# Top two gates by VectorE's sort of eight and match replacement, and most weight roundings ahead of the exponentials, in an attention and mixture-of-experts kernel

## The chip, the cores and the metric

The kernel runs on all 8 cores of one Trainium2 chip. Each core takes 2 of the 16 sequences and the cores do not talk to each other. The metric is the device time in microseconds (us) of the slowest core.

## The reference, cut to what matters

One layer: attention with relative positions and 16 heads of width 8, residual and layer norm, then a mixture of 8 experts of which each token takes the two with the largest gate, residual and layer norm.

```python
x = layernorm(x + attention(x))                       # 16 sequences, 256 tokens, D = 128
gate_scores = softmax(x @ Wg + bg)                    # E = 8 experts
topk_scores, topk_idx = top_k(gate_scores, 2)
h = relu(einsum('bnd,edf->ebnf', x, W1) + b1)         # F = 512
eo = einsum('ebnf,efd->ebnd', h, W2) + b2
x = layernorm(x + sum(topk_scores[..., None] * gathered(eo, topk_idx)))
```

## The kernel before

Every engine has its own instruction list, written by hand, and semaphores tie the lists together. There are two stages.

**Attention** runs 16 steps `s`. In a step TensorE adds content scores (`content`, L403) and relative scores (`relative`, L420), and between them turns the probabilities of step s-2 (`turn_probs`, L435). VectorE takes row maxima (`row_maxima`, L797), ScalarE takes exponentials (`take_exps`, L967), and both copy the turned probabilities (`copy_turned`, L700 and L944). The stationary operand of the content scores, `key_rows`, is spread by GpSimd (`spread_keys`, L276) at every even step for the two steps after next; the one of the relative scores, `rel_rows`, by VectorE (L672). Content scores of step s wait for the exponentials of s-2; turned probabilities for both copies of the step before.

Beside this the expert weights are split into a rounded high part and a rest: ScalarE rounds (`round_weights`, L955), GpSimd subtracts (L343). 16 blocks of 128x512 (`k` = 0 to 15, first all of W1, then W2) pass through 8 buffers `raw`; the load of block k (SyncE, L316) waits until GpSimd is done with block k-8. The table `WEIGHTS_AT` says in which step the blocks stand. On ScalarE they stand behind the step's exponentials, but in step 14, where block 15 stands ahead of them. On GpSimd they stand behind the spread of the same step, and each waits for its rounding, so the next spread stands behind them too.

Late in the attention the first half of the tokens gets its residual and norm: `add_residual(0)` (L740) in step 11, the root on ScalarE (`take_root(1)`, L976), `normalise` (L731) in step 12, `turn_tokens(0)` (L470) at the end of step 13.

**Experts** run 64 chunks `n` (2 halves of 256 tokens, 8 experts, 4 chunks each). For each, TensorE does three matmuls of `hidden` (L583 to L585) and, 6 chunks later, three of `expert_out` (L597, L598, L600); ScalarE takes the relu (L1041), VectorE the high part (L849), GpSimd the low part (L297), which VectorE takes for one chunk in four. Per expert, TensorE turns the output (`turn_expert`, L607) after VectorE has added the expert before it, times its gate, into `x_sb` (`add_expert`, L861).

The gates of a half are made by VectorE in stages of `gates(half, stage)`: 0 shifts the logits, 1 scales the exponentials, 2 picks the largest (`top(half, 0)`, six operations), 3 the second (`top(half, 1)`, five), 4 masks (two, L788 and L789). `AT_GATES` says behind which chunk a stage stands; stages 1 and 2 of half 0 stand in attention step 15. All of these 13 operations work on 128x16 elements, and each waits for the one before it (`link`).

Of the kernel before, what the change touches and what calls it, by code (L numbers as in the profile page):

```python
# [14 lines left out]
P = 128  # L15
# [42 lines left out]
SMALL = 3 * E + E * FC  # L58
# [11 lines left out]
LOW_BY_DVE = 4  # L70


def attention_moe_kernel(nc, w_tok, wT, queries_in, table_in, later_in, small_in, bg, W1, W2, out):
    with ExitStack() as whole:
# [29 lines left out]
        wg_sb, order, b2_sb, b1_sb = small[:, 0:E], small[:, E:2 * E], small[:, 2 * E:3 * E], small[:, 3 * E:]  # L104
# [31 lines left out]
        gate = alloc("gate", [P, PASSES, NB, E])  # L136
        red = alloc("red", [P, NB])
        rest = alloc("rest", [P, NB, E])
        place = alloc("place", [P, NB, E])
        picked = alloc("picked", [P, 2, NB, E])  # L140
# [71 lines left out]
        exp_gates = sem("exp_gates")  # L212

# [17 lines left out]
        AT_GATES = {7: (0, 3), 8: (0, 4), 28: (1, 0), 31: (1, 1), 34: (1, 2), 38: (1, 3), 42: (1, 4)}  # L231
# [5 lines left out]
        def scores_at(s):  # L237
# [8 lines left out]
        WEIGHTS_AT = {2: (0,), 4: (1,), 5: (2,), 6: (3,), 7: (4, 5), 8: (6,), 9: (7, 8), 10: (9,), 11: (10, 11),  # L246
                      12: (12,), 13: (13, 14), 14: (15,)}
# [52 lines left out]
        with nc.Block() as block:  # L300
# [23 lines left out]
            def _(pool):  # L324
                nc.gpsimd.memset(eps[:], EPS).then_inc(eps_set, 1)
                nc.gpsimd.memset(table[:, 1:], 0.0).then_inc(table_zeroed, 1)
# [5 lines left out]
                for s in range(STEPS - 1):  # L332
# [7 lines left out]
                    for k in WEIGHTS_AT.get(s, ()):  # L340
                        pool.wait_ge(w_high, k + 1)
                        (high, low), e = weight_parts(k)
                        nc.gpsimd.tensor_tensor(low[:, e, :], raw[:, k % RAW, :], high[:, e, :].bitcast(F32),  # L343
                                                ALU.subtract).then_inc(w_low, 1)
# [291 lines left out]
            def _(dve):  # L636
# [116 lines left out]
                def top(half, n):  # L753

                    source = rest[:] if n else gate[:, half]
                    link(nc.vector.tensor_reduce(red[:], source, axis=AX.X, op=ALU.max))
                    link(nc.vector.tensor_tensor(place[:], source, per_token(red[:]), ALU.is_equal))
                    link(nc.vector.scalar_tensor_tensor(place[:], place[:], -float(E),
                                                        order[:].unsqueeze(1).to_broadcast([P, NB, E]), ALU.mult,
                                                        ALU.add))  # L760
                    link(nc.vector.tensor_reduce(red[:], place[:], axis=AX.X, op=ALU.min))
                    link(nc.vector.tensor_tensor(picked[:, n], place[:], per_token(red[:]), ALU.is_equal))
                    if n == 0:
                        link(nc.vector.scalar_tensor_tensor(rest[:], picked[:, 0], -2.0, gate[:, half], ALU.mult,
                                                            ALU.add))

                def gates(half, stage):
# [10 lines left out]
                    if stage == 1:  # L778
                        dve.wait_ge(exp_gates, half + 1)
                        link(nc.vector.tensor_reduce(red[:], gate[:, half], axis=AX.X, op=ALU.add))  # L780
                        link(nc.vector.reciprocal(red[:], red[:]))
                        link(nc.vector.tensor_tensor(gate[:, half], gate[:, half], per_token(red[:]), ALU.mult))
                    if stage == 2:
                        top(half, 0)
                    if stage == 3:
                        top(half, 1)
                    if stage == 4:
# [109 lines left out]
            def _(act):  # L897
# [89 lines left out]
                for s in range(STEPS - 1):  # L987
# [16 lines left out]
                    if s == STEPS - 2:  # L1004
                        for k in WEIGHTS_AT[s]:
                            round_weights(k)
# [108 lines left out]
```

## Time and profile before

| what | us |
|---|---|
| three runs | 164.65, 165.05, 149.66 (median 164.65) |
| the profiled execution | 149.81 |
| its span, slowest core (all: 147.0 to 148.0) | 148.0 |
| TensorE, weight loads aside | 137.9 busy (93%) |
| VectorE | 108.9 busy (74%) |
| ScalarE | 99.0 busy (67%) |
| GpSimd | 75.7 busy (51%) |

The span reaches from the first to the last instruction of the slowest core. Busy time of TensorE is modelled, so short pauses of it do not all show as idle time; the starts of its matmuls do show them. In the profile PE is TensorE, DVE VectorE, ACT ScalarE, POOL GpSimd.

### The profile page before, as it was taken

To read this page: it belongs to the slowest core of one execution; us is meant where nothing else is said; L and a number is where in the kernel's file an instruction comes from. 1 tells how busy PE (TensorE), PEld (TensorE's weight loads), DVE (VectorE), ACT (ScalarE), POOL (GpSimd) and SP (SyncE) were. 2 spreads that over 40 slices of the span, in tenths; PEclk is the share of its full clock that TensorE was granted. 3 is DMA by queue.
4 is the path that set the end of the run, shared out by engine and by line. 5 is a ranking of instruction groups with operands and counts; after the bars stand their busy time and mean duration, and the time that the engine had idled before them with its cause. 6 is when DMAs were issued, how large, how long until landed. Compare 5 with 4: busy or idle time off the path is not lost.

```text
span 148.0 us, 5069 instructions; the slowest of 8 cores (147.0 to 148.0 us)
## 1 busy us (share of the span) xinstructions
PE 137.9 (93%) x2088; PEld 121.3 (82%) x2088; DVE 108.9 (74%) x252; ACT 99.0 (67%) x229; POOL 75.7 (51%) x79
## 2 busy tenths in 40 slices
PE   7999999999999979998899999999999998999940
PEld 7465779688888969897799898999989987999920
DVE  0097988675275670777947799998988999999952
ACT  4178987966746667469966595688769665786510
POOL 8100540443353795736839016466876456866720
PEclk9999999999999999999999999999999999999995
DMA  4897000020220242200000000000000000001001
GB/s 143 192 276 259 22 0 4 9 69 0 75 75 27 66 124 75 78 0 4 0 4 4 0 0 4 9 0 0 2 4 0 0 0 0 4 0 40 0 0 35
DMA packets 7335, 5.95 MB, mean 40 GB/s; under 512 B 656, under 2 KB 6032, under 8 KB 7312
## 3 DMA queue, kind: packets, MB, share of 16 engines
q1 hardware_dynamic: 7024, 5.24, 12.2%
q10 hardware_dynamic: 288, 0.39, 1.1%
q8 instruction: 16, 0.26, 0.8%
q14 instruction: 7, 0.06, 0.1%
HBM read 5.37 MB, written 0.26 MB: 38 GB/s over the span
## 4 chain that ended last, share of the span: by engine, by line
PE 63%; DVE 18%; issue 9%; POOL 4%; ACT 3%; DVEq 0%; ACTq 0%
PE ps L420 17%; PE ps L403 10%; PE ps L435 8%; DVE h_high L849 6%; PE ps L451 5%; DVE x_sb L861 4%; PE ps L359 3%; PE ps L488 3%; PE ps L583 2%; PE ps L584 2%; PE ps L585 2%; PE ps L600 2%; POOL key_rows L276 2%; PE ps L597 2%; PE ps L598 2%
## 5 line engine op out<-in xcount | busy, mean ns | idle before, releaser
L297 POOL TENSOR_TENSOR h_low<-h_full,h_high 128x256 fp32r<-128x256 f32 x48 | 35.8, 765 | 24.3 <-DVE h_high L849 24.3
L1041 ACT ACTIVATE h_full<-ps,small 128x256 f32<-128x256 f32 x64 | 29.1, 477 | 13.7 <-PE ps L585 9.7
L967 ACT ACTIVATE probs<-ps,neg_max 128x256 f32<-128x256 f32 x64 | 25.1, 477 | 15.9 <-DVE neg_max L797 15.9
L420 PE MATMUL ps<-table,rel_rows 128*32 128x194 f32 (+59 forms) x1024 | 31.9, 275 | 0.0
L420 PEld LDWEIGHTS ps<-table,rel_rows 128*32 128x32 f32 x1024 | 24.9, 110 | 5.8 <-issue 1.8
L797 DVE TENSOR_REDUCE neg_max<-ps 128x4 f32<-128x1024 f32 x15 | 18.3, 1223 | 10.8 <-PE ps L420 10.7
L276 POOL TENSOR_TENSOR key_rows<-q_key,first_in 128x1024 fp32r<-128x1024 f32 x7 | 16.2, 2314 | 15.1 <-DVE q_key L655 15.1
L849 DVE CAST h_high<-h_full 128x256 fp32r<-128x256 f32 x64 | 21.3, 359 | 2.0 <-ACT h_full L1041 1.7
L403 PE MATMUL ps<-keys,key_rows 128*128 128x256 f32 x128 | 19.4, 294 | 0.8 <-POOL key_rows L276 0.8
L403 PEld LDWEIGHTS ps<-keys,key_rows 128*128 128x128 f32 x128 | 16.3, 189 | 4.1 <-issue 3.8
L343 POOL TENSOR_TENSOR w1l<-raw,w1h 128x512 fp32r<-128x512 f32 x8 | 10.2, 1281 | 18.3 <-ACT w1h L955 18.3
L583 PE MATMUL ps<-xh,w1h 128*128 128x256 f32 x64 | 19.2, 301 | 0.0
L597 PE MATMUL ps<-h_high,w2h 128*128 128x256 f32 x64 | 18.5, 289 | 0.0
L600 PE MATMUL ps<-h_low,w2h 128*128 128x256 f32 x64 | 18.2, 284 | 0.3 <-POOL h_low L297 0.3
L585 PE MATMUL ps<-xh,w1l 128*128 128x256 f32 x64 | 18.0, 282 | 0.0
L584 PE MATMUL ps<-xl,w1h 128*128 128x256 f32 x64 | 18.0, 281 | 0.0
L598 PE MATMUL ps<-h_high,w2l 128*128 128x256 f32 x64 | 17.9, 280 | 0.0
L700 DVE COPY probsT<-ps 128x512 f32<-128x512 f32 x17 | 11.5, 683 | 8.2 <-PE ps L451 6.4
L435 PE MATMUL ps<-later,probs 128*128 128x128 f32 x128 | 16.6, 273 | 0.6 <-issue 0.6
L435 PEld LDWEIGHTS ps<-later,probs 128*128 128x128 f32 x128 | 14.3, 141 | 1.0 <-issue 0.8
L343 POOL TENSOR_TENSOR w2l<-raw,w2h 128x512 fp32r<-128x512 f32 x8 | 10.1, 1285 | 7.7 <-ACT w2h L955 7.7
L600 PEld LDWEIGHTS ps<-h_low,w2h 128*128 128x128 f32 x64 | 12.1, 188 | 0.6 <-POOL h_low L297 0.5
(91 smaller groups left out, 237.2 us busy)
## 6 DMA issues: line engine op xcount, KB each, us to landing
raw<-W_dram SPq DMA_DIRECT2D x16, 256.0 KB, 6.1
table_sb<-table_in_dram SPq DMA_DIRECT2D x1, 320.5 KB, 6.5
wT_sb<-wT_dram ACTq DMA_DIRECT2D x1, 256.0 KB, 3.4
wtok_sb<-w_tok_dram SPq DMA_DIRECT2D x1, 256.0 KB, 7.8
out_dram<-out_sb SPq DMA_DIRECT2D x2, 128.0 KB, 2.1
first_in<-queries_in_dram SPq DMA_DIRECT2D x1, 152.0 KB, 3.2
later<-later_in_dram ACTq DMA_DIRECT2D x1, 128.0 KB, 6.8
small<-small_in_dram SPq DMA_DIRECT2D x1, 28.0 KB, 5.5
```

The lines of the kernel that those rows point to most:

```text
L297: return engine.tensor_tensor(h_low[:, n % HBUF, :], h_full[:, n % FBUF, :], h_high[:, n % HBUF, :].bitcast(F32), ALU.subtract)
L403: nc.tensor.matmul(ps[:, bank, cols], rows.rearrange("p i h b -> p (i h b)"), keys[:, sg, k, :], start=k == 0 and t % 2 == 0, stop=False)
L420: last = nc.tensor.matmul(ps[g * STRIP:g * STRIP + n * SR, bank, cols.start + j0:cols.start + j1], lhs, table[:, sg, window:window + j1 - ...
L435: last = nc.tensor.transpose(ps[:, T_BANK + jh, t * P:(t + 1) * P], probs[:, e % 2, t, jh * P:(jh + 1) * P], ident)
L583: nc.tensor.matmul(o, w1h[:, e, part], xh[:, half, :], start=True, stop=False)
L584: nc.tensor.matmul(o, w1h[:, e, part], xl[:, half, :], start=False, stop=False)
L585: nc.tensor.matmul(o, w1l[:, e, part], xh[:, half, :], start=False, stop=True).then_inc(h_done, 1)
L597: nc.tensor.matmul(o, high, h_high[:, m % HBUF, :], start=c == 0, stop=False)
L600: nc.tensor.matmul(o, high, h_low[:, m % HBUF, :], start=False, stop=c == FC - 1).then_inc(h_used, 1)
L849: nc.vector.tensor_copy(h_high[:, n % HBUF, :], h_full[:, n % FBUF, :]).then_inc(h_high_done, 1)
L967: last = nc.scalar.activation(probs[:, s % 2, t, :], ps[:, bank, cols], ACT.Exp, bias=neg_max[:, s % 2, t:t + 1], scale=1.0)
L1041: nc.scalar.activation(h_full[:, n % FBUF, :], ps[:, h_bank(n), 0:PTOK], ACT.Relu, bias=b1_sb[:, n % CHUNKS:n % CHUNKS + 1], scale=1.0).th ...
```

## The change

Stages 2 to 4 of the gates become two. Stage 2 sorts: `max` puts the 8 gates of a token in falling order, once for each of the two sequences, and a copy takes the first two into `taken`, whose other six places hold -1. Stage 3 runs `match_replace` on the gates, which puts 0 in place of those that equal one of `taken`, once per sequence, and subtracts that from the gates, so that only the two largest stay. `gate` and `rest` get six more columns of -1 for the six idle places of `taken` to meet. Two small memsets on GpSimd fill them at the start. The tensor `order` goes, and with it a column block of the small input. Ties of gates are told apart by place, as before.

`WEIGHTS_AT` becomes two tables with the same 16 blocks in the same order: 9 stand ahead of their step's exponentials on ScalarE, 7 behind. Nearly all come in an earlier place than before.

```diff
-        AT_GATES = {7: (0, 3), 8: (0, 4), 28: (1, 0), 31: (1, 1), 34: (1, 2), 38: (1, 3), 42: (1, 4)}
+        AT_GATES = {7: (0, 3), 28: (1, 0), 31: (1, 1), 34: (1, 2), 38: (1, 3)}
...
-        WEIGHTS_AT = {2: (0,), 4: (1,), 5: (2,), 6: (3,), 7: (4, 5), 8: (6,), 9: (7, 8), 10: (9,), 11: (10, 11),
-                      12: (12,), 13: (13, 14), 14: (15,)}
+        AHEAD_OF_EXPS = {4: 1, 6: 4, 7: 6, 8: 7, 9: 9, 10: 10, 11: 12, 13: 14, 14: 15}
+        BEHIND_EXPS = {2: 0, 4: 2, 5: 3, 6: 5, 8: 8, 10: 11, 12: 13}
...
                 nc.gpsimd.memset(eps[:], EPS).then_inc(eps_set, 1)
+                nc.gpsimd.memset(gate[:, :, :, E:], -1.0).then_inc(fill_set, 1)
+                nc.gpsimd.memset(taken[:, :, TOP_K:], -1.0).then_inc(fill_set, 1)
...
-                    for k in WEIGHTS_AT.get(s, ()):
-                        pool.wait_ge(w_high, k + 1)
-                        (high, low), e = weight_parts(k)
-                        nc.gpsimd.tensor_tensor(low[:, e, :], raw[:, k % RAW, :], high[:, e, :].bitcast(F32),
-                                                ALU.subtract).then_inc(w_low, 1)
+                    for weights in AHEAD_OF_EXPS, BEHIND_EXPS:
+                        if s in weights:
+                            k = weights[s]
+                            pool.wait_ge(w_high, k + 1)
+                            (high, low), e = weight_parts(k)
+                            nc.gpsimd.tensor_tensor(low[:, e, :], raw[:, k % RAW, :], high[:, e, :].bitcast(F32),
+                                                    ALU.subtract).then_inc(w_low, 1)
...
+                def sort_gates(half):
+
+                    for b in range(NB):
+                        last = nc.vector.max(largest[:, b], gate[:, half, b, 0:E])
+                    link(last)
+                    dve.wait_ge(fill_set, 2)
+                    link(nc.vector.tensor_copy(taken[:, :, 0:TOP_K], largest[:, :, 0:TOP_K]))
+
+                def keep_largest(half):
+
+                    for b in range(NB):
+                        last = nc.vector.match_replace(rest[:, b], taken[:, b], gate[:, half, b], 0.0)
+                    link(last)
+                    link(nc.vector.tensor_tensor(gate[:, half, :, 0:E], gate[:, half, :, 0:E], rest[:, :, 0:E],
+                                                 ALU.subtract))
...
                     if stage == 2:
-                        top(half, 0)
+                        sort_gates(half)
                     if stage == 3:
-                        top(half, 1)
-                    if stage == 4:
-                        link(nc.vector.tensor_tensor(place[:], picked[:, 0], picked[:, 1], ALU.add))
-                        link(nc.vector.tensor_tensor(gate[:, half], gate[:, half], place[:], ALU.mult))
+                        keep_largest(half)
...
-                    if s == STEPS - 2:
-                        for k in WEIGHTS_AT[s]:
-                            round_weights(k)
+                    if s in AHEAD_OF_EXPS:
+                        round_weights(AHEAD_OF_EXPS[s])
                     take_exps(s)
...
-                    if s < STEPS - 2:
-                        for k in WEIGHTS_AT.get(s, ()):
-                            round_weights(k)
+                    if s in BEHIND_EXPS:
+                        round_weights(BEHIND_EXPS[s])
```

ScalarE in attention steps 10 to 12, before: `probs` rows are a step's four exponentials, `w2h` rows are roundings, `root` is the root of the first norm.

```order
L967 ACTIVATE probs<-ps,neg_max 128x256 x4
L955 CAST w2h<-raw 128x512
L944 COPY probsT<-ps 128x8x64
L967 ACTIVATE probs<-ps,neg_max 128x256 x4
L955 CAST w2h<-raw 128x512 x2
L976 ACT_TABLE_LOAD
L976 ACTIVATE root<-mv,eps 128x2
L944 COPY probsT<-ps 128x8x64
```

The same place now.

```order
L962 CAST w2h<-raw 128x512
L974 ACTIVATE probs<-ps,neg_max 128x256 x4
L962 CAST w2h<-raw 128x512
L951 COPY probsT<-ps 128x8x64
L962 CAST w2h<-raw 128x512
L974 ACTIVATE probs<-ps,neg_max 128x256 x4
L983 ACT_TABLE_LOAD
L983 ACTIVATE root<-mv,eps 128x2
L951 COPY probsT<-ps 128x8x64
```

The two roundings that stood between the exponentials of step 11 and the table load of the root are gone from there; blocks 10 to 12 are rounded ahead of the exponentials of step 10, behind them, and ahead of those of step 11.

VectorE in the experts stage, where half 1's gates stand, before: `red`, `place`, `picked` and `rest` are small tiles of the gates.

```order
L756 TENSOR_REDUCE red<-gate 128x2
L757 TENSOR_TENSOR place<-gate,red 128x16
L758 SCALAR_TENSOR_TENSOR place<-place,small 128x16
L761 TENSOR_REDUCE red<-place 128x2
L762 TENSOR_TENSOR picked<-place,red 128x16
L764 SCALAR_TENSOR_TENSOR rest<-picked,gate 128x16
L849 CAST h_high<-h_full 128x256 x2
L861 SCALAR_TENSOR_TENSOR x_sb<-ps,gate,x_sb 128x128 x2
```

The same place now, with the stage behind it, which had five operations and then two.

```order
L763 MAX largest<-gate 128x8 x2
L766 COPY taken<-largest 128x2x2
L856 CAST h_high<-h_full 128x256 x2
L868 SCALAR_TENSOR_TENSOR x_sb<-ps,gate,x_sb 128x128 x2
L856 CAST h_high<-h_full 128x256
L300 TENSOR_TENSOR h_low<-h_full,h_high 128x256
L856 CAST h_high<-h_full 128x256
L771 MATCH_REPLACE rest<-taken,gate 128x14 x2
L773 TENSOR_TENSOR gate<-gate,rest 128x2x8
```

Six rows ahead of a pair of high parts have become two rows of three operations; the additions to `x_sb` and the high parts between the stages stand as before.

## Rows read from the trace of the kernel before

**Rows 1.** Timeline of TensorE, attention: start us, us, operation, [idle before <-releaser].
```profile
54.76 1.19 PE L403 MATMUL ps<-keys,key_rows 128*128 128x256 f32 x8 [0.82 <-POOL key_rows L276]
...
64.79 1.19 PE L403 MATMUL ps<-keys,key_rows 128*128 128x256 f32 x8
65.83 1.03 PE L435 MATMUL ps<-later,probs 128*128 128x128 f32 x8
...
68.69 1.22 PE L403 MATMUL ps<-keys,key_rows 128*128 128x256 f32 x8
70.55 1.06 PE L435 MATMUL ps<-later,probs 128*128 128x128 f32 x8 [0.65 <-issue]
...
73.82 0.44 PE L470 MATMUL ps<-later,x_sb 128*128 128x128 f32 x2 [0.25 <-DVE x_sb L731]
...
84.91 1.04 PE L435 MATMUL ps<-later,probs 128*128 128x128 f32 x8
```

**Rows 2.** Timeline of GpSimd, attention, the spreads and what stands ahead of them.
```profile
49.12 2.52 POOL L343 TENSOR_TENSOR w1l<-raw,w1h 128x512 fp32r<-128x512 f32 x2 [2.63 <-ACT w1h L955]
51.60 3.01 POOL L276 TENSOR_TENSOR key_rows<-q_key,first_in 128x1024 fp32r<-128x1024 f32 x1
...
59.89 2.04 POOL L276 TENSOR_TENSOR key_rows<-q_key,first_in 128x1024 fp32r<-128x1024 f32 x1
...
70.41 3.01 POOL L276 TENSOR_TENSOR key_rows<-q_key,first_in 128x1024 fp32r<-128x1024 f32 x1
```

**Rows 3.** Timeline of ScalarE, attention steps 11 and 12.
```profile
65.78 1.57 ACT L967 ACTIVATE probs<-ps,neg_max 128x256 f32<-128x256 f32 x4 [1.42 <-DVE neg_max L797]
67.22 1.15 ACT L955 CAST w2h<-raw 128x512 fp32r<-128x512 f32 x2
...
69.89 0.56 ACT L944 COPY probsT<-ps 128x512 f32<-128x512 f32 x1
```

**Rows 4.** Waits up to 85 us: who waited for whom, us in total, times, longest.
```profile
ACT probs L967 <- DVE neg_max L797: 15.9, 12, 2.0
```

**Rows 5.** Timeline of VectorE, first norm and last step of the attention.
```profile
71.64 2.12 DVE L731 TENSOR_SCALAR x_sb<-attn,mv,rstd 128x128 f32<-128x128 f32 x2
...
85.98 1.29 DVE L700 COPY probsT<-ps 128x512 f32<-128x512 f32 x2
```

**Rows 6.** Timeline of VectorE, half 1's gates, stages 2 to 4.
```profile
116.55 0.17 DVE L756 TENSOR_REDUCE red<-gate 128x2 f32<-128x16 f32 x1
116.75 0.74 DVE L757 TENSOR_TENSOR place<-gate,red 128x16 f32<-128x16 f32 x1
...
118.36 0.49 DVE L849 CAST h_high<-h_full 128x256 fp32r<-128x256 f32 x2
...
120.60 0.16 DVE L756 TENSOR_REDUCE red<-rest 128x2 f32<-128x16 f32 x1
...
122.19 0.49 DVE L849 CAST h_high<-h_full 128x256 fp32r<-128x256 f32 x2
...
124.64 0.73 DVE L789 TENSOR_TENSOR gate<-gate,place 128x16 f32<-128x16 f32 x1
```

**Rows 7.** Timeline of GpSimd, the low part beside stage 2.
```profile
116.71 0.74 POOL L297 TENSOR_TENSOR h_low<-h_full,h_high 128x256 fp32r<-128x256 f32 x1 [0.89 <-DVE h_high L849]
```

**Rows 8.** Timeline of TensorE, three turned experts of half 1.
```profile
115.92 0.29 PE L600 MATMUL ps<-h_low,w2h 128*128 128x256 f32 x1
116.05 0.38 PE L607 MATMUL ps<-later,y_sb 128*128 128x128 f32 x2
...
118.98 0.28 PE L600 MATMUL ps<-h_low,w2h 128*128 128x256 f32 x1
119.52 0.41 PE L607 MATMUL ps<-later,y_sb 128*128 128x128 f32 x2 [0.26 <-DVE x_sb L861]
...
122.49 0.28 PE L600 MATMUL ps<-h_low,w2h 128*128 128x256 f32 x1
123.35 0.41 PE L607 MATMUL ps<-later,y_sb 128*128 128x128 f32 x2 [0.58 <-DVE x_sb L861]
```

More of the change, by code:

```diff
@@ L57 @@
 FIRST_IN = 2 * P + 2 * SG + SR + STRIP
[L58 removed]
+SMALL = 2 * E + E * FC
 PASSES = TILES // NB
@@ L103, in attention_moe_kernel @@
         small = alloc("small", [P, SMALL])
-        wg_sb, order, b2_sb, b1_sb = small[:, 0:E], small[:, E:2 * E], small[:, 2 * E:3 * E], small[:, 3 * E:]
+        wg_sb, b2_sb, b1_sb = small[:, 0:E], small[:, E:2 * E], small[:, 2 * E:]
         bg_sb = alloc("bg_sb", [P, E])
@@ L135, in attention_moe_kernel @@
         logit = alloc("logit", [P, PASSES, NB, E])
-        gate = alloc("gate", [P, PASSES, NB, E])
+        gate = alloc("gate", [P, PASSES, NB, E + FILL])
         red = alloc("red", [P, NB])
-        rest = alloc("rest", [P, NB, E])
-        place = alloc("place", [P, NB, E])
-        picked = alloc("picked", [P, 2, NB, E])
+        rest = alloc("rest", [P, NB, E + FILL])
+        largest = alloc("largest", [P, NB, SORTED])
+        taken = alloc("taken", [P, NB, SORTED])
         h_full = alloc("h_full", [P, FBUF, PTOK])
@@ L751, in per_token @@
                     return row.unsqueeze(2).to_broadcast([P, NB, E])
[L753 to L765, printed above, removed]
+                def sort_gates(half):
[10 more added lines that the diff above has]
+                                                 ALU.subtract))
                 def gates(half, stage):
@@ L983, in gate_exps @@
                     act.wait_ge(shifted, half + 1)
-                    nc.scalar.activation(gate[:, half], logit[:, half], ACT.Exp).then_inc(exp_gates, 1)
+                    nc.scalar.activation(gate[:, half, :, 0:E], logit[:, half], ACT.Exp).then_inc(exp_gates, 1)
                 LAST_PART = STEPS - PART_STEPS
@@ L1085 @@
     rel_mask = np.repeat((own_query[:, :, None] & own_head[:, None, :])[..., None], NB, axis=3) * np.float32(SCALE)
-    order = np.tile(np.arange(E, 2 * E, dtype=np.float32), (P, 1))
     b1T, b2T = np.asarray(L0_ffn_b1).reshape(CHUNKS, P).T, np.asarray(L0_ffn_b2).T
@@ L1093 @@
         "later_in": np.concatenate([np.asarray(L0_attn_Wv).T, np.eye(P, dtype=np.float32)], axis=1),
-        "small_in": np.concatenate([np.asarray(L0_ffn_Wg), order, b2T, b1T], axis=1),
+        "small_in": np.concatenate([np.asarray(L0_ffn_Wg), b2T, b1T], axis=1),
         "bg": np.asarray(L0_ffn_bg),
```

8 lines of the change are left out of this document (6 added, 2 removed).

## The prediction

> **What bounds the kernel now.** I read the page's busy shares first, then the timeline of TensorE from 12 us on, looking for places where a matmul starts later than the one before it allows, and then, at each such place, the timeline of the engine that ends the wait. The reader is to see that TensorE paces the whole program: outside a few places its matmuls follow each other without a break, so the end moves only by what these places give back. Two groups of them have to do with this change.
>
> In the attention there are three. The content scores of step 10 wait 0.82 us for GpSimd's spread of `key_rows` [rows 1]. The turned probabilities of step 13 start 1.86 us after the content scores of that step (68.69 to 70.55), where a step without a wait takes 1.04 (64.79 to 65.83): 0.82 us lost, of which the bracket shows 0.65 as idle [rows 1]. And `turn_tokens(0)` waits 0.25 us for VectorE's `x_sb` [rows 1]. Together 1.89 us.
>
> In the second half of the experts there are two. A turned expert starts 0.13 us after the matmul ahead of it when nothing is late (115.92 to 116.05), but 0.54 and 0.86 us after it at 119.52 and 123.35, each time for VectorE's `x_sb` [rows 8]: 0.41 and 0.73 us lost, 1.14 together. Both follow right behind stages 2 and 3 of half 1's gates [rows 6].
>
> **The change part by part: the roundings.** *Step 10.* GpSimd ran the lows of blocks 4 and 5 for 2.52 us from 49.12, because their roundings stood behind the exponentials of step 7, and only then the spread, which took 3.01 us instead of 2.04 and ended at 54.6 [rows 2]. Now only block 6 belongs to step 7, ahead of its exponentials. Its low can start earlier than 49.12 by those exponentials (1.57 us, as at 65.78 [rows 3]) and one rounding (0.58), near 47.0; it needs 2.52/2 = 1.26 us, so the spread starts near 48.3 and ends near 50.3. The matmul wants it at 53.9. The whole 0.82 us goes, and nothing else is late there, since what is left is waited for only later in the step.
>
> *Step 13.* What TensorE waited for is ScalarE's copy of turned probabilities at 69.89, which ended at 70.45 [rows 1, 3]. Ahead of it stand the exponentials of step 11, two roundings (1.15 us), a table load and the root [rows 3]. The two roundings leave that place: the copy can end 1.15 us earlier, at 69.3, if the root's input is there. TensorE wants it at 68.69 + 1.04 = 69.73. The margin is 0.4 us, and one thing eats from it: GpSimd now subtracts block 12 while VectorE adds the residual (two inputs in SBUF), and VectorE is held until GpSimd is done, as the 128x16 operation of 0.74 us beside a low part of 0.74 us was [rows 6, 7]. By my count that is 0.1 to 0.2 us. The 0.82 us goes.
>
> *The first norm.* `x_sb` took 2.12 us for two operations from 71.64, while GpSimd's spread ran from 70.41 to 73.42 [rows 2, 5]. Block 12 is now rounded before the exponentials at 65.78; low (1.26) and spread (2.04, as at 59.89 where it had no company) then end near 69.1. Without it the norm is ready before 73, and the 0.25 us goes.
>
> *What the roundings cost where they stand now.* Each is 0.58 us (1.15/2) of ScalarE ahead of the exponentials. ScalarE waited 12 times for row maxima, 15.9 us in total, 1.3 us a time, and 1.42 us at step 11 [rows 3, 4]. So each is covered by ScalarE's own wait for VectorE's maxima. If that cover were gone it would cost 0.58 us a step, 4.6 us over the eight steps that change. Queued behind a rounding are the step's exponentials, and behind these TensorE's content scores two steps on. The loads from HBM into the buffers run steps ahead, in the order as before.
>
> Bounds of this part: nothing if the spreads stay late, 1.89 us if all three go. I take 1.89.
>
> **The gates.** Stage 2 took 118.36 - 116.55 = 1.81 us, stage 3 122.19 - 120.60 = 1.59 us, and stage 4 a held operation of 0.73 and a short one, with its gap 0.93 [rows 6]: 4.33 us. A 128x16 operation has a pace of 0.2 us: (1.81 - 0.57)/6, where 0.57 is what the one of 0.74 took beyond its kin of 0.17. No row shows `max` or `match_replace`. Their nearest row is the reduction over 128x16, 0.17 us, so I take 0.2 us for each, with 0.1 as the end below and 1.6 as the end above, a little less than the longest operation of these rows took, the first of the two at 71.64 that was held until 73.42 [rows 2, 5]. Stage 2 is then 0.6 us free of GpSimd and 1.2 us when its copy is held behind a low part; stage 3 the same. Saved: 0.6 to 1.2 us ahead of the first late place, which asks for 0.41; 1.0 to 2.2 us in all ahead of the second, which asks for 1.14. Stage 4 adds 0.93. So at most 0.1 us stays. VectorE is then no longer behind when the first output norm comes at 130 us, which may give 0.1 to 0.3 us more there; I count 0.2 for that and for a third small delay, less the 0.1. The part gives 1.14 + 0.2 = 1.34 us.
>
> Half 0's gates give nothing: behind stage 2, VectorE copies turned probabilities at 85.98, and these leave TensorE only when the transposes of 84.91 (1.04 us) are through [rows 1, 5]; earlier maxima only wait for them. Stage 3 and 4 of half 0 stand where no matmul was late. The memsets run while the first loads are still under way, and the smaller input is out of every path.
>
> Here the trace shows who is held: an operation with two inputs in SBUF took 0.74 us beside GpSimd's low part, the reduction just before it 0.17 [rows 6, 7]. The Trainium skill ("SBUF — State Buffer", Who interferes with whom) says why this speaks against the change: a plain fp32 copy inside SBUF may take both port pairs of VectorE and then blocks against GpSimd, and so does an operation with two SBUF inputs, while one with a single input outside these modes does not. By that rule the copy into `taken` and the subtraction are held each time, and `max` and `match_replace` never. The Trainium skill ("VectorE: DVE Perf Modes", Two Vector instructions with no wait between them) also lists the match replacement as a load of the values and the replacement, two instructions; no run here shows it yet.
>
> **The sum.** 1.89 + 1.34 = 3.23 us. The profiled execution took 149.81 us, 1.81 beyond its span of 148.0; the change is inside the span. 149.81 - 3.23 = 146.6 us. The median of the runs shown, 164.65, belongs with the slower two of three; the profiled execution goes with the one of 149.66, and my number is for runs like these. A change of about 2% (3.0 us) is what a measurement of this kernel can tell from none; the line is at 146.8.
>
> **Rivals.**
> - *Held and doubled.* Each small operation left on VectorE is held (stages of 1.2 us), and a match replacement costs two paces, 0.4 us more per stage 3. Then 0.6 + 1.59 - 1.6 = 0.6 us is saved ahead of the second late place, which keeps 0.5 us: 146.6 + 0.5 = 147.1 us. For it speaks that three such operations of before were held; against it that the low parts are not always under way.
> - *The sort costs what it saves.* At 0.9 to 1.0 us per `max` or `match_replace` the gates take 4 x 1.0 + 0.4 = 4.4 us again, and only the roundings pay: 149.81 - 1.89 = 147.9 us. Against it: no operation on 16 elements took more than 0.17 unless held.
> - *The roundings don't do what they are moved for.* The new lows hold VectorE's residual or spread elsewhere, or the ninth and later blocks wait for their buffers, and the late places move instead of going: 149.81 - 1.34 = 148.5 us.
> - *Both come to nothing*: 149.8 us.
> - *Slower.* The sort and match operations are of another kind, with a long fixed time t each on a VectorE that has no slack in half 1. Half 1's gates then take 4t + 0.4 against 4.33, and half 0's stage 2, right ahead of the last row maxima, 2t + 0.2 against six paces, 1.2 us, with no room behind it. Against the 1.89 us of the roundings it turns into a loss from t = 1.1 us. At t = 1.6: 2.5 + 2.2 - 1.89 = 2.8 us slower, 152.6 us. Nothing in the trace speaks for such a t but that these operations never ran in it.
>
> **How the numbers follow.** Forecast 0.54; held and doubled 0.10; sort without gain 0.13; roundings without gain 0.14; nothing 0.04; slower 0.05. The time is the forecast's, 146.6 us, with 145.7 to 146.8 as its own range (below: half of the delays at the first output norm and at half 1's logits go too). Up to 148.5 the range takes in the next three; it leaves out the last two, the upper part of the fourth and a little below, some 0.18. Faster by over 2%: the forecast alone, 0.54. Slower by over 2%: most of the last, 0.04. Within: 0.42.
>
> **What would show it.** In the changed kernel's profile: the spread for step 10 starts before 49 us, takes 2.0 us and no TensorE wait names it; the turned probabilities of step 13 start 1.05 us behind the content scores; the two `x_sb` operations of the first norm take under 0.7 us; turned experts of half 1 follow their matmul by 0.13 us; `max` and `match_replace` last 0.2 us or less each. The prediction is wrong if exponentials start later than their maxima by a rounding, if the copy of step 13's turned probabilities ends more than 1.04 us behind the start of that step's content scores, or if TensorE shows new waits for VectorE between 115 and 127 us.

## The result, and the profile after

| | before | after |
|---|---|---|
| runs, us | 149.53 to 165.05, median 149.89 of 6 | 145.93 to 164.09, median 146.17 of 6 |
| profiled execution | 149.81 | 146.06 |
| its span, slowest core | 148.0 | 144.3 |
| VectorE busy | 108.9 (74%) | 104.4 (72%) |
| TensorE busy, weight loads aside | 137.9 (93%) | 136.8 (95%) |

The ratio is 0.9762, 95% interval 0.9744 to 0.9779: 2.4% faster, against 146.6 us forecast (ratio 0.979, by the profiled execution). In many executions some cores ran at a granted clock of 0.82 and took 162 to 163 us, so times below are of executions with every core near full clock, and "span" is the median span of the cores near full clock, 147.6 us before and 143.5 us after. On other chips the changed kernel's span was 143.6 us, and one execution of it took 145.62 us, so single executions settle nothing under half a microsecond.

Where the lead comes from can be read off TensorE alone. I took the start of the same matmul in both traces, as a mean over the eight cores, and listed where the difference grows:

| place | lead gained, us | forecast |
|---|---|---|
| before any part that the change touches | 0.08 | none |
| content scores of step 10 | 0.86 | 0.82 |
| turned probabilities of step 13 | 0.78 | 0.82 |
| `turn_tokens(0)` | 0.31 | 0.25 |
| small drifts up to 118 us | 0.12 | none |
| turned experts of half 1, first and second late place | 0.40, 0.79 | 0.41, 0.73 |
| third turned expert, one more, turned expert behind the first output norm | 0.16, 0.10, 0.31 | 0.2 in the sum for these together |
| sum | 3.91 | 3.23 |

The mean span of the eight cores fell by 3.94 us (147.54 to 143.60), 0.03 from the table's sum.

First the attention. The timeline of TensorE (start us, us, engine line operation output<-inputs, in brackets idle before it and its releaser) at the places of [rows 1]:

```profile
54.35 1.22 PE L410 MATMUL ps<-keys,key_rows 128*128 128x256 f32 x8
...
68.31 1.22 PE L410 MATMUL ps<-keys,key_rows 128*128 128x256 f32 x8
69.37 1.07 PE L442 MATMUL ps<-later,probs 128*128 128x128 f32 x8
...
72.32 0.44 PE L477 MATMUL ps<-later,x_sb 128*128 128x128 f32 x2
```

All brackets are gone. The turned probabilities start 1.06 us behind the content scores of their step, where it was 1.86. The timeline of GpSimd tells why the first place is free (compare [rows 2]):

```profile
45.70 2.52 POOL L350 TENSOR_TENSOR w1l<-raw,w1h 128x512 fp32r<-128x512 f32 x2 [1.26 <-ACT w1h L962]
48.19 2.02 POOL L279 TENSOR_TENSOR key_rows<-q_key,first_in 128x1024 fp32r<-128x1024 f32 x1
...
66.03 2.25 POOL L279 TENSOR_TENSOR key_rows<-q_key,first_in 128x1024 fp32r<-128x1024 f32 x1
```

The spread starts at 48.19, takes 2.02 us and is there at 50.2, four microseconds ahead of the matmul at 54.35. The later one starts at 66.03 instead of 70.41 and is through at 68.3, before VectorE begins the first norm. ScalarE and VectorE around that norm, each in its timeline (ScalarE against [rows 3], VectorE against [rows 5]):

```profile
63.84 0.65 ACT L962 CAST w2h<-raw 128x512 fp32r<-128x512 f32 x1
65.41 1.57 ACT L974 ACTIVATE probs<-ps,neg_max 128x256 f32<-128x256 f32 x4 [0.91 <-DVE neg_max L804]
67.21 1.28 ACT L983 ACT_TABLE_LOAD   x1 [0.23 <-DVE mv L730]
...
68.70 0.56 ACT L951 COPY probsT<-ps 128x512 f32<-128x512 f32 x1
```

```profile
70.92 0.60 DVE L738 TENSOR_SCALAR x_sb<-attn,mv,rstd 128x128 f32<-128x128 f32 x2
...
84.49 1.29 DVE L707 COPY probsT<-ps 128x512 f32<-128x512 f32 x2 [0.76 <-PE ps L442]
```

One rounding stands ahead of the exponentials and these still wait 0.91 us for their maxima: the rounding was taken out of a wait. The copy of turned probabilities ends at 69.26, 0.11 us before its matmul could start. Table load and root now wait for VectorE's `mv`, the moments of the first norm (0.23 us), so part of what ScalarE was relieved of went into that wait. The first norm takes 0.60 us for two operations instead of 2.12. At 84.49 VectorE waits 0.76 us for TensorE, where it did not wait before [rows 5]: what half 0's gates take less went into that wait, which is why they had nothing to give. In the waits up to 85 us the exponentials' line answers to [rows 4]:

```profile
ACT probs L974 <- DVE neg_max L804: 12.5, 10, 1.8
```

Now the gates of half 1, VectorE's timeline over stages 2 and 3 ([rows 6] before):

```profile
114.96 0.23 DVE L763 MAX8 largest<-gate 128x8 f32<-128x8 f32 x2
115.23 0.66 DVE L766 COPY taken<-largest 128x4 f32<-128x4 f32 x1
115.92 0.50 DVE L856 CAST h_high<-h_full 128x256 fp32r<-128x256 f32 x2
...
118.18 0.08 DVE L771 MATCH_VALUE_LOAD rest<-taken,gate 128x8 f32 x1
118.25 0.15 DVE L771 MATCH_REPLACE8 rest<-taken,gate 128x14 f32<-128x14 f32 x1
...
118.40 0.15 DVE L771 MATCH_REPLACE8 rest<-taken,gate 128x14 f32<-128x14 f32 x1
118.58 0.53 DVE L773 TENSOR_TENSOR gate<-gate,rest 128x16 f32<-128x16 f32 x1
119.14 0.49 DVE L856 CAST h_high<-h_full 128x256 fp32r<-128x256 f32 x2
```

And the low parts that GpSimd had under way at that time ([rows 7]):

```profile
115.13 0.73 POOL L300 TENSOR_TENSOR h_low<-h_full,h_high 128x256 fp32r<-128x256 f32 x1 [0.89 <-DVE h_high L856]
...
118.34 0.73 POOL L300 TENSOR_TENSOR h_low<-h_full,h_high 128x256 fp32r<-128x256 f32 x1 [0.56 <-DVE h_high L856]
```

Stage 2 takes 115.92 - 114.96 = 0.96 us, where it took 1.81; stage 3 takes 119.14 - 118.18 = 0.96, where it took 1.59; stage 4 is gone. In each stage one operation is held until GpSimd's low part is through: the copy of 128x4 ends at 115.89, GpSimd's low at 115.86; the subtraction ends at 119.11, the low at 119.07. The second match replacement (118.40 to 118.55) lies fully inside the low part at 118.34 and is no longer than the first. The tile view over both halves (duration in ns, min/median/max) says the same (MATCH_VALUE_LOAD took 74 to 79):

```profile
L771 DVE MATCH_REPLACE8 rest<-taken,gate x4: 150/152/154, 90.8 to 118.4; 128x14 f32<-128x14 f32 x4
L766 DVE COPY taken<-largest x2: 171/415/659, 82.2 to 115.2; 128x4 f32<-128x4 f32 x2
```

The copy into `taken` took 171 ns in half 0 and 659 in half 1. That is the rule of the Trainium skill ("SBUF — State Buffer", Who interferes with whom): a copy that runs in a mode with both port pairs of VectorE, and an operation with two SBUF inputs, block against a GpSimd operation that reads SBUF, while a single-input operation outside those modes does not. The trace agrees: copy and subtraction were held, the match replacement was not. Here no `max` lies wholly inside a low part; in the third and fourth kernels with later places, below, 32 of them do, and took 0.15 to 0.17 us.

TensorE at the two places of [rows 8]:

```profile
117.36 0.28 PE L607 MATMUL ps<-h_low,w2h 128*128 128x256 f32 x1
117.48 0.38 PE L614 MATMUL ps<-later,y_sb 128*128 128x128 f32 x2
...
120.41 0.28 PE L607 MATMUL ps<-h_low,w2h 128*128 128x256 f32 x1
120.53 0.38 PE L614 MATMUL ps<-later,y_sb 128*128 128x128 f32 x2
```

Both turned experts start 0.12 us after the matmul ahead of them, the step without a wait.

### The profile page after: what moved, and what is told of

Its sections match the earlier page's. It is cut to its first block, busy times and chain, and to the rows that moved or that the text cites. A ratio compares the mean times of both kernels' runs of the same rounds, so it can differ in the third digit from the quotient of the medians.

```text
span 144.3 us, 5063 instructions; the slowest of 8 cores (143.1 to 144.3 us)
## 1 busy us (share of the span) xinstructions
PE 136.8 (95%) x2088; PEld 121.2 (84%) x2088; DVE 104.4 (72%) x242; ACT 99.0 (69%) x229; POOL 74.2 (51%) x81
## 4 chain that ended last, share of the span: by engine, by line
PE 84%; DVE 7%; issue 4%; ACT 2%; POOL 1%; DVEq 0%; ACTq 0%
PE ps L427 21%; PE ps L410 12%; PE ps L442 10%; PE ps L458 5%; PE ps L590 4%; PE ps L592 4%; PE ps L607 4%; PE ps L591 4%; PE ps L604 4%; PE ps L605 3%; DVE h_high L856 3%; PE ps L366 3%; PE ps L495 3%; PE ps L614 2%; DVE x_sb L868 2%
## 5 line engine op out<-in xcount | busy, mean ns | idle before, releaser
L974 ACT ACTIVATE probs<-ps,neg_max 128x256 f32<-128x256 f32 x64 | 25.1, 479 | 12.6 <-DVE neg_max L804 12.5
L427 PE MATMUL ps<-table,rel_rows 128*32 128x4 f32 (+60 forms) x1024 | 32.3, 275 | 0.3 <-issue 0.3
L856 DVE CAST h_high<-h_full 128x256 fp32r<-128x256 f32 x64 | 22.0, 369 | 3.5 <-ACT h_full L1046 3.3
L279 POOL TENSOR_TENSOR key_rows<-q_key,first_in 128x1024 fp32r<-128x1024 f32 x7 | 14.4, 2060 | 15.0 <-DVE q_key L662 15.0
```

The source lines that it names most:

```text
L427: last = nc.tensor.matmul(ps[g * STRIP:g * STRIP + n * SR, bank, cols.start + j0:cols.start + j1], lhs, table[:, sg, window:window + j1 - ...
L856: nc.vector.tensor_copy(h_high[:, n % HBUF, :], h_full[:, n % FBUF, :]).then_inc(h_high_done, 1)
L974: last = nc.scalar.activation(probs[:, s % 2, t, :], ps[:, bank, cols], ACT.Exp, bias=neg_max[:, s % 2, t:t + 1], scale=1.0)
```

## The experiments

**One part at a time.** First the gates with the old table of roundings.

```diff
-        AHEAD_OF_EXPS = {4: 1, 6: 4, 7: 6, 8: 7, 9: 9, 10: 10, 11: 12, 13: 14, 14: 15}
-        BEHIND_EXPS = {2: 0, 4: 2, 5: 3, 6: 5, 8: 8, 10: 11, 12: 13}
+        WEIGHTS_AT = {2: (0,), 4: (1,), 5: (2,), 6: (3,), 7: (4, 5), 8: (6,), 9: (7, 8), 10: (9,), 11: (10, 11),
+                      12: (12,), 13: (13, 14), 14: (15,)}
...
```

The loops that read the table are those of the kernel before.

> The new gate stages with the old table of roundings. Theory (the late places add up, each on its own): TensorE's three late places of the attention stay as before (0.82, 0.82 and 0.25 us in the prediction's count), the places behind half 1's gates and the two small ones behind them go, some 1.6 us: 148.2 us, ratio 0.989. Rival (VectorE's relief also helps the attention, or needs the early roundings): over 2.2 us or under 1.0 us, ratio under 0.985 or over 0.993.

Measured: span 145.6 us over 50 cores against 147.65 for the kernel before on that chip, 2.0 us less. TensorE:

```profile
54.67 1.19 PE L408 MATMUL ps<-keys,key_rows 128*128 128x256 f32 x8 [0.83 <-POOL key_rows L279]
...
70.48 1.06 PE L440 MATMUL ps<-later,probs 128*128 128x128 f32 x8 [0.65 <-issue]
...
73.72 0.44 PE L475 MATMUL ps<-later,x_sb 128*128 128x128 f32 x2 [0.23 <-DVE x_sb L736]
```

The three waits of the attention stand as in [rows 1], those of the experts are gone: the turned expert at 118.81 follows its matmul by 0.12 us. Place by place the lead over the kernel before is 0.42, 0.80, 0.17, 0.06 and 0.26 in half 1's experts, 1.71 us where 1.6 was expected, and the rest is start and drift.

Then the roundings with the old gates: the kernel before, with the two new tables in place of `WEIGHTS_AT`.

```diff
-        WEIGHTS_AT = {2: (0,), 4: (1,), 5: (2,), 6: (3,), 7: (4, 5), 8: (6,), 9: (7, 8), 10: (9,), 11: (10, 11),
-                      12: (12,), 13: (13, 14), 14: (15,)}
+        AHEAD_OF_EXPS = {4: 1, 6: 4, 7: 6, 8: 7, 9: 9, 10: 10, 11: 12, 13: 14, 14: 15}
+        BEHIND_EXPS = {2: 0, 4: 2, 5: 3, 6: 5, 8: 8, 10: 11, 12: 13}
...
```

> The old thirteen operations for the top two gates, with the new tables of roundings. Theory: the attention's three late places go, 1.9 to 2.0 us: 147.9 us, ratio 0.987; the turned experts of half 1 still start 0.54 and 0.86 us behind the matmul ahead of them. Rival (part of the late places in the experts came from the attention's lateness): ratio under 0.983.

Measured: 147.68 and 147.59 us, span 145.6 us, also 2.0 less. The lead is 0.87 at step 10, 0.78 at step 13 and 0.31 at `turn_tokens(0)`, 1.97 us as with the whole change, and TensorE's waits in half 1 are those of [rows 8] (0.53 us between the matmul and the turned expert at 116.77, and 0.87 at the second place):

```profile
119.73 0.28 PE L602 MATMUL ps<-h_low,w2h 128*128 128x256 f32 x1
120.60 0.41 PE L609 MATMUL ps<-later,y_sb 128*128 128x128 f32 x2 [0.59 <-DVE x_sb L863]
```

The two parts add up: 2.0 + 2.0 = 4.0, and the whole gives 3.94 to 4.1. Within 0.1 us neither makes room for the other or takes from it.

**One rounding at a time.** In the changed kernel, blocks 5 and 6 go behind the exponentials of step 7, as 4 and 5 stood before.

```diff
-        AHEAD_OF_EXPS = {4: 1, 6: 4, 7: 6, 8: 7, 9: 9, 10: 10, 11: 12, 13: 14, 14: 15}
-        BEHIND_EXPS = {2: 0, 4: 2, 5: 3, 6: 5, 8: 8, 10: 11, 12: 13}
+        AHEAD_OF_EXPS = {4: (1,), 6: (4,), 8: (7,), 9: (9,), 10: (10,), 11: (12,), 13: (14,), 14: (15,)}
+        BEHIND_EXPS = {2: (0,), 4: (2,), 5: (3,), 7: (5, 6), 8: (8,), 10: (11,), 12: (13,)}
...
```

> The changed kernel with blocks 5 and 6 rounded behind the exponentials of step 7, so that GpSimd does two lows between them and the spread, as before. Theory (that pair alone made step 10's content scores late): TensorE waits 0.8 to 0.9 us there again and nowhere else more: 147.0 us, ratio 0.982 to the kernel before. Rival (the spread was late for its length of 3.0 us beside VectorE, or from the whole table): no wait, or more than 1.3 us.

Measured: span 144.5 us over 18 cores, 0.9 to 1.0 above the changed kernel, with 0.90 us of it at step 10's content scores. One execution took 146.55 us, only 0.4 above the changed kernel's median; the span and the matmuls are the better evidence. GpSimd, then TensorE:

```profile
48.71 2.53 POOL L349 TENSOR_TENSOR w1l<-raw,w1h 128x512 fp32r<-128x512 f32 x2 [5.16 <-ACT w1h L961]
51.19 3.00 POOL L279 TENSOR_TENSOR key_rows<-q_key,first_in 128x1024 fp32r<-128x1024 f32 x1
```

```profile
54.34 1.19 PE L409 MATMUL ps<-keys,key_rows 128*128 128x256 f32 x8 [0.83 <-POOL key_rows L279]
```

The chain of [rows 2] is back whole: late lows, a spread of 3.00 us instead of 2.02, and the same wait in front of step 10.

The other one: blocks 11 and 12 both behind the exponentials of step 11, as 10 and 11 stood before. The same kernel ran under two labels.

```diff
-        AHEAD_OF_EXPS = {4: 1, 6: 4, 7: 6, 8: 7, 9: 9, 10: 10, 11: 12, 13: 14, 14: 15}
-        BEHIND_EXPS = {2: 0, 4: 2, 5: 3, 6: 5, 8: 8, 10: 11, 12: 13}
+        AHEAD_OF_EXPS = {4: (1,), 6: (4,), 7: (6,), 8: (7,), 9: (9,), 10: (10,), 13: (14,), 14: (15,)}
+        BEHIND_EXPS = {2: (0,), 4: (2,), 5: (3,), 6: (5,), 8: (8,), 11: (11, 12), 12: (13,)}
...
```

> The changed kernel with blocks 11 and 12 rounded behind the exponentials of step 11, as the pair before. Theory: ScalarE's copy is 1.15 us later, so the turned probabilities of step 13 start 0.8 us late, and the spread for step 14 runs beside the first norm, whose two operations take 2.1 us, so turn_tokens waits 0.3 us: together 1.1 us, 147.3 us, ratio 0.983. Rival (the root's wait for the variance, not the roundings, holds the copy): step 13 is not late and only 0.3 us comes back.

> The kernel of e4_step11_back once more, for a profile at the full clock. Theory: turned probabilities of step 13 start 0.8 us late again, the spread for step 14 takes 3.0 us and holds the first norm's two operations, 2.1 us, and turn_tokens is late by 0.3 us: 147.3 us. Rival: only one of the two comes back.

Measured: 147.44 us (one execution), span 144.8 over 8 cores under the first label, 144.7 over 4 under the second, 1.1 to 1.2 above the changed kernel. Read in the second profile: 0.81 us at the turned probabilities of step 13, 0.30 at `turn_tokens(0)`. ScalarE, GpSimd, VectorE and TensorE:

```profile
66.04 1.15 ACT L961 CAST w2h<-raw 128x512 fp32r<-128x512 f32 x2
...
68.71 0.56 ACT L950 COPY probsT<-ps 128x512 f32<-128x512 f32 x1
```

```profile
69.21 3.00 POOL L279 TENSOR_TENSOR key_rows<-q_key,first_in 128x1024 fp32r<-128x1024 f32 x1
```

```profile
68.78 1.55 DVE L678 TENSOR_TENSOR rel_rows<-q_rel,first_in 128x1024 f32<-128x1024 f32 x1
...
70.45 2.12 DVE L737 TENSOR_SCALAR x_sb<-attn,mv,rstd 128x128 f32<-128x128 f32 x2
```

```profile
67.50 1.22 PE L409 MATMUL ps<-keys,key_rows 128*128 128x256 f32 x8
69.37 1.07 PE L441 MATMUL ps<-later,probs 128*128 128x128 f32 x8 [0.65 <-issue]
```

The turned probabilities start 1.87 us behind the content scores of their step (67.50 to 69.37), where the changed kernel takes 1.06: the copy that they wait for ends at 69.27, behind the two roundings. GpSimd's spread overlaps VectorE's (until 70.33) and lasts 3.00 us to 72.21; VectorE's norm, from 70.45, ends 0.36 us behind it. So each of the three late places in the attention is tied to the place of one or two blocks.

**How much of VectorE's time counts in half 1.** Here copy, match replacement, subtraction and the fills give way to one operation per sequence: a gate is kept where it is at least the second of the sorted eight. Where gates tie with that one, all of them are kept.

```diff
-                    link(nc.vector.tensor_copy(taken[:, :, 0:TOP_K], largest[:, :, 0:TOP_K]))
...
-                        last = nc.vector.match_replace(rest[:, b], taken[:, b], gate[:, half, b], 0.0)
+                        kept = gate[:, half, b, 0:E]
+                        last = nc.vector.scalar_tensor_tensor(kept, kept, largest[:, b, TOP_K - 1:TOP_K], kept,
+                                                              ALU.is_ge, ALU.mult)
...
-                    link(nc.vector.tensor_tensor(gate[:, half, :, 0:E], gate[:, half, :, 0:E], rest[:, :, 0:E],
-                                                 ALU.subtract))
```

> The changed kernel with a still shorter choice of the top two: max as it is, then one operation per sequence that keeps the gates not below the second largest; the copy, the match replacement, the subtraction and the fills go, and gates that tie with the second largest are all kept. Half 1's two stages take about 0.25 and 0.35 us instead of 0.96 and 0.96. Theory (behind the change TensorE no longer waits for half 1's gates, so VectorE's time there is worth nothing more): 146.0 us, within 0.3 us of the changed kernel, ratio 0.975. Rival (each tenth of VectorE counts while it is busy through and through): 1.2 us less, 144.9 us, ratio 0.968.

Measured: 146.23 us (one execution), span 143.65 over 32 cores, the changed kernel's time. VectorE over the same two stages:

```profile
113.85 0.23 DVE L761 MAX8 largest<-gate 128x8 f32<-128x8 f32 x2
114.11 0.98 DVE L852 CAST h_high<-h_full 128x256 fp32r<-128x256 f32 x2
...
116.86 0.36 DVE L768 SCALAR_TENSOR_TENSOR gate<-gate,largest 128x8 f32<-128x8 f32 x2
117.25 0.93 DVE L852 CAST h_high<-h_full 128x256 fp32r<-128x256 f32 x2
```

Stage 2 is down from 0.96 to 0.26 us, stage 3 from 0.96 to 0.39, and nothing comes of it: no matmul was late there any more, and TensorE's starts keep their distance to those of the changed kernel within 0.1 us through the whole stage. One more thing can be read: the pair of high parts behind each stage takes 0.98 and 0.93 us instead of 0.50 and 0.49. Of 1.27 us taken away, 0.92 come back at once as a hold on the next operation that blocks against GpSimd.

The other direction: six chained `max` more in half 1's stage 2, their results unused.

```diff
+                    if half == 1:
+                        for _ in range(6):
+                            link(nc.vector.max(largest[:, 0], gate[:, half, 0, 0:E]))
```

> The changed kernel with six more max operations, each waiting for the one before, in half 1's stage 2: 1.2 us more on VectorE there, results unused. Theory (the room at that place is what the old stage of 1.81 us lacked, 1.81 - 0.41 = 1.40, so with 0.96 + 1.2 = 2.16 us the turned expert is 0.76 us late, and the next 0.1 more): 0.9 us more, 147.0 us. Rival (plain groups before and behind give the time back, no wait over 0.3 us): 146.2 us.

Measured: span 144.85 us over 10 cores, 1.2 to 1.3 above the changed kernel, where 0.9 was expected. VectorE, then TensorE:

```profile
115.05 1.19 DVE L769 MAX8 largest<-gate 128x8 f32<-128x8 f32 x6
```

```profile
116.45 0.28 PE L607 MATMUL ps<-h_low,w2h 128*128 128x256 f32 x1
117.44 0.41 PE L614 MATMUL ps<-later,y_sb 128*128 128x128 f32 x2 [0.71 <-DVE x_sb L871]
```

A chained `max` costs 1.19/6 = 0.20 us, the pace that the prediction took from the 128x16 operations. 1.2 us more make the first turned expert 0.84 to 0.87 us late and the next one 0.13 to 0.16. So the changed kernel had about 0.35 us of slack at the first place. On the four cores of this profile another 0.20 us is lost at the turned expert behind the first output norm, at 133 us, which the expectation had left out, and 0.16 was lost before the edit's place, which I can't tie to it.

**The waits that are left.** By its starts TensorE is late by 0.49 us at the values product (the turned probabilities) and by 0.45 us at half 1's logits in the changed kernel; the brackets show the part seen as idle:

```profile
89.43 1.96 PE L458 MATMUL ps<-probsT,values 128*32 128x128 f32 x64 [0.33 <-issue]
...
106.77 0.58 PE L488 MATMUL ps<-small,xfull 128*128 128x8 f32 x4 [0.29 <-DVE xl L754]
```

Both go if the items stand a chunk later. Four kernels try it. The first moves everything by a chunk.

```diff
-        AT_TURN, AT_VALUES, AT_HEADS, AT_RESIDUAL, AT_ROOT, AT_NORMALISE = 4, 8, 10, 11, 14, 17
-        AT_XT, AT_SPLIT, AT_LOGITS, AT_EXP = 22, 24, 27, 28
-        AT_GATES = {7: (0, 3), 28: (1, 0), 31: (1, 1), 34: (1, 2), 38: (1, 3)}
+        AT_TURN, AT_VALUES, AT_HEADS, AT_RESIDUAL, AT_ROOT, AT_NORMALISE = 4, 9, 11, 12, 14, 17
+        AT_XT, AT_SPLIT, AT_LOGITS, AT_EXP = 22, 24, 28, 29
+        AT_GATES = {7: (0, 3), 29: (1, 0), 32: (1, 1), 34: (1, 2), 38: (1, 3)}
```

> The changed kernel with two of TensorE's waits that it left taken up: the last value products one chunk later (and the turned heads and the residual with them), the second half's logits one chunk later (and their exponentials, stages 0 and 1 with them). Theory (TensorE waits 0.49 us there for VectorE's copy of turned probabilities and 0.45 us for the split tokens, and both are ready one chunk, 0.7 us, later): 0.9 us less, 145.2 us, ratio 0.970. Rival (the wait moves to the turned heads or to the norm of half 1 behind them): under 0.3 us less, ratio 0.975 or more.

Measured: 146.06 us, span 143.65 over 20 cores, no gain. Both waits went (0.40 and 0.50 us) and the lead stood at 1.05 us at the logits, 0.17 of it from the start of the trace; then 0.98 us was given back at one place, and 0.1 more at each of two later ones. ScalarE, then TensorE:

```profile
109.65 0.22 ACT L991 ACTIVATE gate<-logit 128x16 f32<-128x16 f32 x1 [0.76 <-DVE logit L785]
```

```profile
110.28 0.44 PE L614 MATMUL ps<-later,y_sb 128*128 128x128 f32 x2 [0.74 <-ACT y_sb L1032]
```

The exponential of the gates waits 0.76 us for its logits, and the expert output queued behind it on ScalarE keeps TensorE waiting. The later logits had left the exponential too little room.

The second moves the values, heads and residual alone.

```diff
-        AT_TURN, AT_VALUES, AT_HEADS, AT_RESIDUAL, AT_ROOT, AT_NORMALISE = 4, 8, 10, 11, 14, 17
+        AT_TURN, AT_VALUES, AT_HEADS, AT_RESIDUAL, AT_ROOT, AT_NORMALISE = 4, 9, 11, 12, 14, 17
```

> Of e7_slots_later only the first shift: value products, turned heads and residual one chunk later, the logits of half 1 where the changed kernel has them. Theory (e7's profile: the products were no longer late, and nothing behind them was up to the logits): the 0.49 us of that wait stay gained, the logits wait of 0.45 us stays: 145.7 us, 0.5 us under the changed kernel, ratio 0.973. Rival (what is gained in the middle is given back before the end, as it was in e7): within 0.2 us of the changed kernel.

Measured: 145.42 and 145.53 us, against 150.15 and 150.52 for the kernel before on that chip, ratio 0.9677 (0.9623 to 0.973) from two executions each; span 143.3 over 26 cores against 143.5 to 143.6 of the changed kernel. By spans 0.2 to 0.3 us remains, where 0.5 was expected. In the profile the lead grows by 0.40 us at the values product and all of it stands at the end, so nothing of note was given back behind it. These are two cores only, and they were 0.37 us late from the start.

The third gives the exponential of the gates one chunk more.

```diff
-        AT_XT, AT_SPLIT, AT_LOGITS, AT_EXP = 22, 24, 27, 28
-        AT_GATES = {7: (0, 3), 28: (1, 0), 31: (1, 1), 34: (1, 2), 38: (1, 3)}
+        AT_XT, AT_SPLIT, AT_LOGITS, AT_EXP = 22, 24, 28, 30
+        AT_GATES = {7: (0, 3), 29: (1, 0), 33: (1, 1), 35: (1, 2), 39: (1, 3)}
```

> Both shifts of e7_slots_later, with half 1's exponentials another chunk later, behind ScalarE's copy of the expert output, and stages 1 to 3 moved to fit. Theory (e7 gave its gain back where ScalarE waited 0.76 us for VectorE's stage 0 ahead of that copy, and TensorE 0.9 us for the copy): ScalarE no longer waits, both waits of TensorE stay gone: 145.2 us, ratio 0.970. Rival (the table load of 1.28 us has no place in these chunks that TensorE does not feel): a new wait of 0.4 us or more behind the table load, 145.7 us or more.

Measured: span 143.2 us over 48 cores, 0.3 to 0.4 less than the changed kernel where 1.0 was expected. The lead is 0.97 us at the logits (0.09 of it from the start), and then TensorE waits 0.35 and 0.22 us behind half 1's gates, which now stand where VectorE has no slack.

There the shorter choice of the two largest should pay. The fourth kernel joins these places with the single operation per sequence (ties all kept, as above); beside it on the same chip ran the changed kernel itself.

> The slots of e10_exps_later with the short choice of e5_threshold (ties with the second largest all kept). In e10 TensorE waited again 0.35 and 0.22 us for VectorE behind half 1's gates. Theory (the same saving on VectorE that was worth nothing in e5 is worth something where TensorE waits for it): these two waits go, 0.5 to 0.6 us less than e10, spans near 142.7 us, 144.7 us, 1.3 to 1.5 us under the changed kernel. Rival (the waits came from the table load and ScalarE, not from the gates' operations): no change to e10, spans near 143.2 us.

> The changed kernel itself, on the chip of e11_threshold_slots, to compare with it. Both theories: 146.2 us, spans near 143.6 us, ratio 0.976.

Measured: 145.24 us against 145.62, one execution each; spans 143.1 (22 cores) against 143.6 (24 cores), where 142.7 was expected. Against the third kernel's 143.2, on another chip, that is 0.1 us and not the 0.5 to 0.6 of the theory. TensorE at the second of the two experts, then VectorE and GpSimd at stage 3:

```profile
119.25 0.28 PE L605 MATMUL ps<-h_low,w2h 128*128 128x256 f32 x1
119.68 0.41 PE L612 MATMUL ps<-later,y_sb 128*128 128x128 f32 x2 [0.15 <-DVE x_sb L864]
```

```profile
117.27 1.42 DVE L768 SCALAR_TENSOR_TENSOR gate<-gate,largest 128x8 f32<-128x8 f32 x2
```

```profile
117.22 1.44 POOL L300 TENSOR_TENSOR h_low<-h_full,h_high 128x256 fp32r<-128x256 f32 x2 [0.57 <-DVE h_high L852]
```

The first expert follows by 0.12 us, and 0.31 us of the second stay (119.25 to 119.68 against 0.12). The shorter choice is not short here: its two operations of stage 3 read two inputs in SBUF, each began beside a low part of GpSimd's, and the pair took 1.41 to 1.43 us on all eight cores, where it took 0.36 in the kernel above, and stage 3 as a whole 0.76 in the third kernel. So the theory's saving at the second wait was never made, and the rival's table load is not needed to explain it. The kernel's span is 0.4 to 0.5 us under the changed one's, and that is all that came of 0.94 us of waits.

## Why the prediction came out as it did

*TensorE paces, and the end moves by what its late places give back.* Shown: the leads at single matmuls add up to 3.91 of the span's 3.94 us, and no place took any of it away again.

*The roundings, 1.89 us.* Measured 1.95 to 1.97. Each of the three links was tested by putting blocks back: the order of step 7 costs 0.9 to 1.0 us, that of step 11 costs 0.81 + 0.30. The cost on ScalarE was nothing, as forecast: the wait of the exponentials fell from 15.9 us [rows 4] to 12.5, in all nine steps with a rounding ahead they start 0.03 to 0.04 us behind their maxima, and no content score came late. In step 13 the cover was nearly used up: 0.05 us of wait was left of 1.20. The copy of step 13 was forecast to come with a margin of 0.4 us, less 0.1 to 0.2 because GpSimd would hold VectorE's residual. It ended 0.11 us ahead of its matmul (69.26, 69.37), and the hold was not the reason: the residual took 0.42 to 0.43 us on every core, before and after, and it was GpSimd's spread beside it that took 2.25 us. What ate the margin is that `mv` comes 2.98 us behind the start of the maxima in both kernels (67.50 and 67.13 us), so that with the roundings gone the table load meets a wait. The place was free by 0.11 us, closer than the prediction's working had it.

*Half 1's gates, first and second late place, 1.14 us.* Measured 1.19. The stages came to 0.96 us, between the 0.6 and 1.2 of the forecast. 0.20 us for a `max` was right for a chained one; the two unchained ones of a stage overlap and take 0.23 together. A match replacement is two instructions, but the pair has a pace of 0.15 us.

*What comes behind them.* This is the term that was mis-sized. The sum holds 0.2 us for the third delay and the first output norm; the 0.1 that its text takes off for what stays of the first two is not taken off in the 1.34. Measured: 0.16 + 0.10 + 0.31 = 0.57 us, and nothing stayed. The same sum is in the gates alone: 0.17 + 0.06 + 0.26 = 0.49. The kernel with six operations more lost 0.20 us at the same output norm, so that place follows what VectorE does in half 1's gates. The 0.7 us by which the forecast is short of the fall of the mean span (3.23 against 3.94) is this term by 0.4, 0.2 of start and drift, which no part of the change accounts for, and 0.1 at the five places of the sum. The profiled executions differ by 3.75 and the medians by 3.7.

*Half 0's gates, nothing.* Held: VectorE now waits 0.76 us for TensorE ahead of the copies at 84.49, about what those gates take less.

*Rivals.* "Held and doubled" was half right: in half 1 both holds came, though not each time as the prediction read the rule (half 0's copy took 171 ns), but no doubling, and with 0.96 us a stage nothing of the second wait was left. "The sort costs what it saves" fell with 149 to 169 ns for a `max`, "slower" with it. "The roundings don't do what they are moved for" fell with the roundings alone, 2.0 us.

*My experiments on what is left* did less well than the prediction: by spans I expected 0.9 to 1.0 us three times from two waits of 0.94 us in sum, and got 0, 0.4 and 0.5. A lead of 0.9 us was there at 107 us each time. It met the next item in line: an exponential a chunk too early, then gates on a VectorE without slack, then a stage 3 that GpSimd held.

## What to carry to other kernels

Where one engine paces, list the places at which it starts late and trace each back to the item that ended last; work taken from another engine is worth exactly those delays and not its own duration: 4.33 us of gates gone down to 1.92 gave 1.7, and another 1.27 off them gave nothing. A short operation can be put ahead of a longer one for free where its engine waits anyway, and it moves everything that hangs on it on the other engines. Before a wait is removed by shifting items, look at what comes next on each queue, since a lead runs into it.

## What the runs showed of the hardware

- `max` over 8 elements (MAX8) takes 0.15 to 0.17 us, a second without a wait starts 0.08 us later, and a chained one has a pace of 0.20. MATCH_VALUE_LOAD takes 0.08 and MATCH_REPLACE8 0.15 us on 14 elements, and the load of the second pair starts before the replacement of the first has ended. None was held beside GpSimd: over all profiles 248 replacements lie wholly inside a low part and took 0.15 to 0.16 us, and so do 32 MAX8, which took 0.15 to 0.17.
- The hold is as long as what is left of GpSimd's operation and has little to do with the size of the held one: 0.66 us for a copy of 128x4, which takes 0.17 alone.
- Taking the held operation away passes the hold on: the next high parts took 0.98 and 0.93 us instead of 0.50 and 0.49. How long a small operation with two SBUF inputs takes is set by what runs beside it: a pair on 128x8 elements took 0.36 us in one kernel and 1.42 in another.
- GpSimd is kept as well: its spread of `key_rows` took 3.01 us at two places in [rows 2] and 3.00 with either order put back, and 2.02 and 2.25 at these places in the changed kernel. With step 11's order back it began at 69.21, and VectorE's own spread was under way until 70.33: 1.1 us of overlap. VectorE's spread took 1.55 us there, and 1.22 in the changed kernel. I read this as the two engines taking turns, operation by operation, although GpSimd had its next one ready. The Trainium skill ("SBUF — State Buffer", Who interferes with whom) has the blocking go both ways, and the trace agrees.
